# A linear-attention and mixture-of-experts layer: the fold in four groups, and the closing steps of the attention pass written out with VectorE doing their small work

**Profile.** One profiled execution on the slowest core, in us unless ns is written; L12 is line 12 of the kernel. 1 busy time (PEld: TensorE's weight loads), 2 busy tenths in 40 slices (PEclk: granted clock), 3 DMA queues, 4 the chain that ended last, 5 costly groups with the idle time before them and its releaser, 6 DMA issues.

```text
span 2463.3 us, 64597 instructions
## 1 busy us (share of the span) xinstructions
PE 2234.5 (91%) x11850; PEld 1922.4 (78%) x11851; DVE 1487.0 (60%) x4836; ACT 1237.6 (50%) x2643; POOL 956.6 (39%) x1128
## 2 busy tenths in 40 slices
PE   7999799999989999995698999989999898989980
PEld 5887488888858888884588988878889787978970
DVE  4555467777767777775555555565554555555546
ACT  3344456666655666663344454555444544454433
POOL 1212015555525555556333333333334333333432
PEclk9999899999999999997799999999999999999995
DMA  3234102333333333333897888888777777777767
GB/s 121 85 120 126 61 26 100 120 118 116 126 127 115 129 108 118 119 130 129 251 225 186 184 205 177 189 197 177 149 154 140 187 154 154 140 170 147 139 110 294
DMA packets 165230, 358.64 MB, mean 146 GB/s; under 512 B 21168, under 2 KB 21168, under 8 KB 165040
## 3 DMA queue, kind: packets, MB, share of 16 engines
q0 software_dynamic: 60512, 144.74, 28.4%
q1 hardware_dynamic: 91216, 173.89, 23.3%
q10 hardware_dynamic: 13440, 39.33, 4.8%
HBM read 178.21 MB, written 179.66 MB: 145 GB/s over the span
## 4 chain that ended last, share of the span: by engine, by line
PE 38%; issue 4%; DMA 3%; ACTq 3%; ACT 2%; DVE 1%; POOL 1%; DVEq 1%; SPq 0%; POOLq 0%
PE bank L465 7%; PE bank L467 6%; PE bank L466 6%; PE bank L456 4%; PE bank L482 3%; PE bank L486 2%; PE bank L475 2%; PE bank L484 2%; PE bank L483 2%; PE bank L485 2%; DMA LATE<-w_in 1%; DMA RAW<-w_in 1%; ACTq L325 1%; POOL sorted_rows L1525 1%; ACT WB L333 1%
## 5 line engine op out<-in xcount | busy, mean ns | idle before, releaser
L1459 POOL DMA_INDIRECT moe_sum<-Y,aidx x276 | 432.1, 1565 | 783.6 <-DMA moe_sum<-Y,aidx 404.0
L929 PE MATMUL bank<-WB,XH 128*128 128x512 f32 x1536 | 477.3, 392 | 0.0
L465 PE MATMUL bank<-WB,XL 128*128 x1104 | 399.5, 362 | 0.0
L467 PE MATMUL bank<-WB,XH 128*128 x1104 | 373.9, 339 | 0.0
L466 PE MATMUL bank<-WB,XH 128*128 x1104 | 372.3, 337 | 0.0
L929 PEld LDWEIGHTS bank<-WB,XH 128*128 128x128 f32 x1536 | 290.7, 189 | 58.3 <-issue 0.5
L929 PE MATMUL bank<-WB,XL 128*128 128x512 f32 x768 | 316.0, 411 | 10.4 <-DVE XL L1241 10.4
L929 PE MATMUL bank<-WB,SH 128*128 128x512 f32 x1024 | 317.3, 391 | 0.0
L709 DVE SCALAR_TENSOR_TENSOR BIG<-BIG,bank x276 | 95.9, 347 | 357.1 <-ACT BIG L527 270.5
L1525 POOL DMA_INDIRECT sorted_rows<-BIG,pos x256 | 265.7, 1038 | 94.6 <-issue 94.6
L527 ACT ACTIVATE BIG<-bank x276 | 91.4, 331 | 346.2 <-PE bank L467 320.3
(11 more groups left out here) (215 smaller groups left out, 4266.8 us busy)
## 6 DMA issues: line engine op xcount, KB each, us to landing
BIG<-sorted_rows SPq DMA_DIRECT2D x278, 274.0 KB
Y<-x_in SPq DMA_DIRECT2D x64, 256.0 KB, 2.8
RAW<-w_in ACTq DMA_DIRECT2D x15, 768.0 KB
LATE<-w_in ACTq DMA_DIRECT2D x15, 768.0 KB
sorted_rows<-BIG SPq DMA_DIRECT2D x33, 274.0 KB
moe_sum<-LATE SPq DMA_DIRECT2D x34, 256.0 KB, 3.0
LATE<-x_in SPq DMA_DIRECT2D x32, 256.0 KB
RAW<-wo_in SPq DMA_DIRECT2D x16, 512.0 KB, 3.5
```

The lines of the kernel that those rows point to most:

```text
L465: nc.tensor.matmul(eu[s][:, 0:UP], XL[:, s, k, :], wh, start=k == 0, stop=False)
L467: last = nc.tensor.matmul(eu[s][:, 0:UP], XH[:, s, k, :], wl, start=False, stop=k == KC - 1)
L929: last = nc.tensor.matmul(ps, w, m, start=start and i == 0, stop=stop and i == len(terms) - 1)
L1459: nc.gpsimd.indirect_dma_start(acc_dram[:, :], bass.IndirectOffsetOnAxis(aidx[:, s:s + 1], 0), rows, None, compute_op=ALU.add).then_inc(s_ ...
```

**Starting point.**

- time, median of 3 runs: 2469.23 us (2468.17 to 2470.07)
- the profiled execution: its time, its span: 2465.01 us, 2463.3 us
- busy: PE, DVE, ACT, POOL: 91%, 60%, 50%, 39%
- mean granted TensorE clock: 0.962 of full speed
- PE busy, 251.0 to 271.0 us / granted clock: 14.72 of 20.0 us / 0.84
- PE busy, 271.0 to 295.5 us (the first fold) / granted clock: 17.49 of 24.5 us / 0.93
- PE busy, 708.0 to 732.5 us (the second fold) / granted clock: 17.29 of 24.5 us / 0.93
- PE busy, 1135.8 to 1200.7 us (closing steps and tables) / granted clock: 16.94 of 64.9 us / 0.59
- POOL busy, 1135.8 to 1200.7 us: 40.14 of 64.9 us

**Reference program.**

```python
x = x + layernorm(attn(layernorm(x)))            # x: (2, 2048, 512) f32
x = x + layernorm(moe(layernorm(x)))

def attn(h):                                     # 16 heads, 4 kv heads, head size 128
    q, k, v = h @ Wq.T + bq, h @ Wk.T + bk, h @ Wv.T + bv
    sq, sk = elu(q) + 1, elu(k) + 1
    kv = einsum('bhsd,bhse->bhde', sk, v)        # one 128x128 matrix per kv head and batch
    norm = einsum('bhsd,bhd->bhs', sq, sk.sum(axis=2))
    return (einsum('bhsd,bhde->bhse', sq, kv) / (norm[..., None] + 1e-6)) @ Wo.T

def moe(x):                                      # 32 experts, 8 per token, inner size 192
    weights, idx = top_k(softmax(x @ wg.T), 8)
    weights = weights / weights.sum(-1)
    return sum over the 8 of weights * ((silu(x @ w1[e]) * (x @ v1[e])) @ w2[e])
```

**Change tried.** The fold is cut into four groups of four heads, and group g follows quarter g of the first tile instead of all sixteen heads following quarter 3. kv is turned ahead of quarter 0, each batch has a place of its own for it, and the PSUM banks of the fold are the output's two for batch 0 and the q banks in turn for batch 1. The closing steps are written out as `drain` functions for ScalarE and VectorE, and GpSimd's is shorter: there the residual add, all of the norms but the power, the page flags and the page notes go to VectorE, and GpSimd keeps the powers, the padding and the sends. Conversion of expert 0's low weights moves into the table part on VectorE; expert 1's high weights are converted ahead of the load of expert 2.

```diff
+        def fold_bank(b, h):
+            return po[h % 2][:, :] if b == 0 else pq[(h // GROUP + 1 + h) % 2][:, :]
...
@@ moe_act
+            for piece in range(len(PIECES)):
+                weights_high(act, 1, 1, 1, piece)
             act.wait_ge(s_elo, 1)
             load_weights(act, 2, 0)
-            for piece in range(len(PIECES)):
-                weights_high(act, 1, 1, 1, piece)
@@ moe_dve
             settled()
+            for piece in range(len(PIECES)):
+                weights_low(dve, 0, 0, 0, piece)
             steps = TILES // 4
@@ TensorE
-            def fold(b):
-                pe.wait_ge(s_xl, TILES + BATCH_TILES * b + 2)
+            def fold_turn(b):
+                pe.wait_ge(s_xl, TILES + BATCH_TILES * b + 1)
                 for h in range(KV_HEADS):
                     last = nc.tensor.transpose(pt[:, h * P:(h + 1) * P], kvs[b][:, h, 0:HEAD_DIM], ident[:, :])
                 last.then_inc(s_kt, 1)
+            def fold_group(b, g):
                 pe.wait_ge(s_ktc, b + 1)
-                pe.wait_ge(s_zq, 64 * b + 4)
-                for h in range(HEADS):
+                for i in range(GROUP):
+                    h = g * GROUP + i
+                    if b and i < 2:
+                        pe.wait_ge(s_zq, 4 * BATCH_TILES * b + g + i)
                     if h >= 2:
                         pe.wait_ge(s_mlo, HEADS * b + h - 1)
...
-                    nc.tensor.matmul(pq[h % 2][:, :], kvt[:, h // GROUP, :], raw2[h // 2 % 2][:, (h % 2) * HID:(h % 2 + 1) * HID],
+                    nc.tensor.matmul(fold_bank(b, h), kvt[b][:, h // GROUP, :], raw2[h // 2 % 2][:, (h % 2) * HID:(h % 2 + 1) * HID],
                                      start=True, stop=True).then_inc(s_m, 1)
-                pe.wait_ge(s_mlo, HEADS * (b + 1))
...
+                        if fixed and c == 0 and t in (0, BATCH_TILES):
+                            fold_turn(b)
...
+                        if fixed and b and 0 < j - 4 * BATCH_TILES <= CHUNKS:
+                            pe.wait_ge(s_mlo, HEADS + GROUP * (j - 4 * BATCH_TILES))
...
-                    if fixed and c == 3 and t in (0, BATCH_TILES):
-                        fold(b)
+                    if fixed and t in (0, BATCH_TILES):
+                        fold_group(b, c)
+                        if c == 3:
+                            pe.wait_ge(s_mlo, HEADS * (b + 1) if b == 0 else HEADS + GROUP)
@@ ScalarE (turned, row_norm, exps, row_out: the steps of b_body, now functions)
+            def drain():
+                last = TILES - 1
+                turned(last - 1)
+                row_norm(last, 1)
+                exps(last - 1)
+                turned(last)
+                act.wait_ge(s_q, 4 * TILES)
+                for piece in range(len(PIECES)):
+                    weights_high(act, 0, 0, 0, piece)
+                exps(last)
+                row_out(last - 1, 0)
+                row_out(last, 1)
@@ VectorE (pages_needed, note_pages: as GpSimd had them; place_rows: the last third of place)
+            def rstd(slot, s_in, s_mid, s_out, n, s_used):
+                wait(dve, s_used, n - 1)
+                dve.wait_ge(s_in, n)
+                stand(dve)
+                nc.vector.tensor_scalar(ve[:, slot:slot + 1], mv[:, slot, 1:2], NORM_EPS, None, ALU.add).then_inc(s_mid, 1)
+                dve.wait_ge(s_mid, 2 * n)
+                stand(dve)
+                nc.vector.tensor_scalar(nmr[:, slot:slot + 1], mv[:, slot, 0:1], rs[:, slot:slot + 1], -1.0, ALU.mult,
+                                        ALU.mult).then_inc(s_out, 1)
+            def drain():
+                last = TILES - 1
+                def second_norm(t, s):
+                    dve.wait_ge(s_on, t + 1)
+                    dve.wait_ge(s_xres[s], (t - s) * 8 + 16)
+                    nc.vector.tensor_tensor(XRES[:, s, :], XRES[:, s, :], on, ALU.add).then_inc(s_x2, 1)
+                    dve.wait_ge(s_x2, t + 1)
+                    mean_var(XRES[:, s, :], 2, s_2bs, s_2mv, t + 1, s_2rs)
+                    rstd(2, s_2mv, s_2ve, s_2rs, t + 1, s_row)
...
+                scaled_low(4 * TILES - 2, 0)
+                list_places(last - 3, 0)
+                second_norm(last - 1, 0)
+                scaled_low(4 * TILES - 1, 1)
+                note_pages(dve, last - 3, 0)
+                last_pages(last - 3)
+                route(last - 2, 1)
+                take_pages(last - 2)
+                dve.wait_ge(s_o, 4 * TILES)
+                mean_var(po[1][:, :], 1, s_obs, s_omv, TILES, s_ors)
+                rstd(1, s_omv, s_ove, s_ors, TILES, s_on)
+                give_pages(last - 2, 1)
+                give_rows(last - 2, 1)
+                second_norm(last, 1)
+                route(last - 1, 0)
+                take_pages(last - 1)
+                give_pages(last - 1, 0)
+                give_rows(last - 1, 0)
+                route(last, 1)
+                take_pages(last)
+                give_pages(last, 1)
+                give_rows(last, 1)
@@ GpSimd
             def drain():
                 last = TILES - 1
-                residual(last - 1, 0)
-                rstd(2, s_2mv, s_2ve, s_2rs, last, s_row)
-                note_pages(last - 3, 0)
-                send(last - 3, 0, 0, 3)
-                pages_needed(last - 2)
-                rstd(1, s_omv, s_ove, s_ors, last + 1, s_on)
...
-                send(last - 1, 0, 3, 8)
-                send(last, 1, 0, 8)
+                root(2, s_2ve, last)
+                send(last - 3, 0, 0, 5)
+                root(1, s_ove, TILES)
+                send(last - 3, 0, 5, TOP_K)
+                root(2, s_2ve, TILES)
                 set_pads()
+                send(last - 2, 1, 0, TOP_K)
+                send(last - 1, 0, 0, TOP_K)
+                send(last, 1, 0, TOP_K)
```

More of the change, by code:

```diff
@@ L124, in layer @@
         kvs = [t[:, :].rearrange("p (h n) -> p h n", h=KV_HEADS) for t in (kvs0, kvs1)]
-        kvt = kvs0[:, 0:HID].rearrange("p (h n) -> p h n", h=KV_HEADS)
-        x2t = kvt
+        kvt = [t[:, 0:HID].rearrange("p (h n) -> p h n", h=KV_HEADS) for t in (kvs0, kvs1)]
+        x2t = kvt[0]
         ksumb = [RAW[:, 2048:2048 + HID], ksum1]
@@ L326, in load_weights, with pages_needed, note_pages @@
                                   w2_in[bass.ds(e, 1), P:FFN, :].rearrange("a p n -> p (a n)")).then_inc(s_ewr[i], 16)
+        def pages_needed(eng, t):
+            eng.wait_ge(s_rk, 2 * t + 2)
+            wait(eng, s_used, t)
+            wait(eng, s_plist, 2 * t)
+            wait(eng, s_notep, t)
+            stand(eng)
+            eng.tensor_scalar(need[:, :], carry[:, :], 0.0, None, ALU.is_gt).then_inc(s_need, 1)
+        def note_pages(eng, t, s):
+            eng.wait_ge(s_page, t + 1)
+            wait(eng, s_pst, 16 * t)
+            wait(eng, s_pages, t)
+            eng.tensor_tensor(pages[:, :], pages[:, :], need[:, :], ALU.add).then_inc(s_plist, 1)
+            eng.tensor_tensor(plist[:, :, 1], page[:, s, :], need[:, :], ALU.mult).then_inc(s_notep, 1)
+            eng.wait_ge(s_plist, 2 * t + 1)
+            eng.wait_ge(s_notep, t + 1)
+            eng.tensor_tensor(plist[:, :, 0], pages[:, :], need[:, :], ALU.mult).then_inc(s_plist, 1)
         def weights_high(act, e, q, i, piece):
@@ L1140, in _, with fold_turn, fold_group @@
             kv_out(1)
-            def fold(b):
+            def fold_turn(b):
                 act.wait_ge(s_kt, b + 1)
-                nc.scalar.activation(kvt[:, :, :].rearrange("p h n -> p (h n)"), pt[:, :], ACT.Copy).then_inc(s_ktc, 1)
-                for h in range(HEADS):
+                nc.scalar.activation(kvt[b].rearrange("p h n -> p (h n)"), pt[:, :], ACT.Copy).then_inc(s_ktc, 1)
+            def fold_group(b, g):
+                for h in range(g * GROUP, (g + 1) * GROUP):
                     act.wait_ge(s_m, HEADS * b + h + 1)
-                    nc.scalar.activation(m_hi[:, h * HID:(h + 1) * HID], pq[h % 2][:, :], ACT.Copy).then_inc(s_mhi, 1)
+                    nc.scalar.activation(m_hi[:, h * HID:(h + 1) * HID], fold_bank(b, h), ACT.Copy).then_inc(s_mhi, 1)
@@ new lines, in turned, with row_norm, exps @@
+            def turned(t):
+                act.wait_ge(s_rt, t + 1)
+                wait(act, s_lgt, t)
+                nc.scalar.activation(x2t[:, :, :].rearrange("p k n -> p (k n)"), pr[:, :], ACT.Copy).then_inc(s_x2t, 1)
+            def row_norm(t, s):
+                act.wait_ge(s_2rs, t + 1)
+                nc.scalar.activation(row[:, s, :], XRES[:, s, :], ACT.Identity, bias=nmr[:, 2:3], scale=rs[:, 2:3]).then_inc(s_row, 1)
+            def exps(t):
+                act.wait_ge(s_nmx, t + 1)
+                act.wait_ge(s_ix, t + 1)
+                nc.scalar.activation(ex[:, :], lg[:, :], ACT.Exp, bias=negmax[:, 0:1]).then_inc(s_ex, 1)
@@ L1149, in b_body, with row_out @@
+            def row_out(t, s):
+                wait(act, s_sc[s], (t - s) * 64)
```

(81 more changed lines are left out.)

**Effect.** New time over old: 0.996, so close to no change.

The changed kernel takes 2454.97 us (median of 9 executions, 2444.64 to 2461.78), the kernel before, beside it, 2464.90 us (9 executions, 2461.40 to 2470.07). The ratio is 0.996 with a 95% interval of 0.9943 to 0.9977: faster by 6 to 14 us, where 28 us were forecast. The profiled execution took 2454.20 us.

What follows compares the result with a forecast made beforehand. TensorE was taken to bound the kernel, but to wait at both folds and in the closing steps, where the chain runs through GpSimd. 11 + 7.5 + 9.5 = 28 us gave 2441 us, range 2431 to 2455 us.

Steps and rivals of the forecast that it cites:

- Second fold: Fold from 708.1 to 733.2 us: of 9 us of TensorE waiting, 7.5 us come back; q banks are shared, so less is hidden.
- First fold: Fold from 265.7 to 295.55 us: of 13 us waiting, 11 us come back, Wo loads and evacuations running under q matmuls.
- Closing steps: GpSimd's 32 sends: only pads and powers, some 4 us, stay between them, so the last goes out about 9.5 us earlier.
- The other step: Closing steps: the page table shortens too and should be ready at about the time at which the sends land.
- What was gained ahead of the experts: Folds and closing steps, ahead of the experts: their summed 28 us were taken off the whole time, giving 2441 us.
- The other way that was named: Closing steps: ScalarE copies tile 30's row late, sends stop, expert 2's weights delay first tiles; about 2475 us, slower 0.03.

**Why the prediction was right in direction and wrong in size.**

The prediction held that the kernel becomes faster, by 28 us: 11 us at the first fold, 7.5 us at the second and 9.5 us in the closing steps. Measured are 10 us (ratio 0.996, 0.9943 to 0.9977). The main cause of what was measured is the grouped fold: put into the kernel before by itself it gives a ratio of 0.9957 (0.9941 to 0.9974), 2453.2 against 2462.7 us, as much as the whole change. The new closing steps by themselves give 0.9982 (0.9959 to 1.0005), which cannot be told from nothing.

- **Second fold, forecast 7.5 us: about as forecast.** The output after it starts 13.6 us earlier, 7.5 us more than after the first; counted between routing matmuls it is 6.7 to 8.7 us, by the profile of the old fold that is compared. Between groups TensorE has q matmuls and outputs to do, and the fold's own waits are down to 0.56 to 0.88 us a group.
- **First fold, forecast 11 us: 6.1 us, of which 4.7 us lasted.** The step that failed is that the loads of Wo and the evacuations of the banks would both run under the q matmuls between the groups, so that 2 of 13 us of waiting are left. The loads do: the four waits for Wo of the old first fold are gone. The evacuations do only in part: 8.3 us of waits for them are left. ScalarE works in program order, and in tile 0 it stands at the previous quarter's scale, waiting for VectorE's norm, when the next group's banks are full: it reached the second group's at 264.43 us, after matmuls issued at 261.06 us. TensorE waited 2.8, 1.5 and 2.0 us inside the last three groups, and behind the longest wait its granted clock was 0.50: four matmuls took 3.49 us where they take 1.98 us. It was 0.54 again for 3.6 us after the fold, which cost the other 1.4 us; with the fold alone the clock was 1.00 there. That the last q matmul of the old order ended at 265.7 us was misread: it is a transpose that ended then, and the last q matmul ended at 264.0 us. The step that failed does not hang on this.
- **Closing steps, forecast 9.5 us: 4.5 us in the profiled execution, and nothing that can be told from zero in the medians.** The step that failed is that only pads and powers, some 4 us, would stay between GpSimd's sends. From the first to the last send it is 49.2 us, not 43. Besides the pads and a power there is an interval of 3.19 us instead of 1.27 us after the first send, a wait of 1.79 us until VectorE delivers the variance, and one of 3.29 us before tile 31's sends. VectorE, which now makes what the sends need, stands still there between its own short operations. The other step, that the page table is ready at about the time at which the sends land, held in four of the six profiles with the new steps, this one included. In the other two the longer stalls fell into the table and it ended last. One has TensorE's waits between experts left out (results written instead of added, nothing loaded or converted from expert 2 on): there the table ended at 1185.92 us, 18 us after the last send was issued. The other has 128 empty instructions put into VectorE's program: there it ended 15 us after the last send. How late it ends seems to vary from execution to execution: without the waits between experts four executions of the changed kernel spread over 14 us, and four of the kernel before over 2.5 us. What stops VectorE is not known.
- **What was gained ahead of the experts was taken to arrive whole at the end: that is not settled.** In the first profiles the changed kernel is 18.1 us ahead at the experts' first turn and 11.5 us at the end. Three further pairs of profiles, which differ from the first only in the expert part, have it 15.6, 14.9 and 5.8 us ahead at the first turn, so 18.1 us is the largest of four and their mean is 13.6 us. The expert part was 7.0 us longer at the same idle time in the first pair, with TensorE's granted clock lower behind the waits between experts: one minus the clock, summed, is 38 us against 27 us. With an eighth of the weights loaded and with results written instead of added the changed kernel's part is also longer, by 8.6 and 5.3 us; with those waits left out both parts take 1084 us. But a second profile of the changed kernel's expert code, with 128 empty instructions far ahead of it, has 1190.0 us where the first has 1193.7 us and the kernel before 1186.7 us. Whether the change shifts the odds there or these are chance is open.
- **The other way that was named did not occur.** It was that ScalarE copies tile 30's row too late and the sends stop for it. The copy is done at 1143.8 us, and tile 30's sends begin at 1146.53 us, without a gap. Expert 2's weights were not waited for either: ScalarE begins to convert them at 1185.09 us, 18 us after their loads were issued, and does not wait for a transfer.

**What to carry to other kernels.**

When work is moved off the engine that ends a stage, sum up the chain of the engine that takes it as well: here GpSimd had less to do, but its sends then waited for VectorE, and in two of six profiles VectorE's table ended the stage, some 8 and 11 us later than the sends alone would have (an estimate from the last send and its landing). Work slotted between other work is hidden only if every engine that must finish it is free then; here a full bank waited for ScalarE's place in its own program, not for ScalarE's average load. And a gain of half a per cent ahead of a long part that varies by as much needs each half of the change measured alone, and more than one profile: the first pair showed 18.1 us at the experts' first turn, a later one 5.8 us, and the medians show 10 us at the end.

**What the runs showed of the hardware.**

The spread between executions of one kernel goes in good part with the granted clock. Of 14 executions of the kernel before on one chip the fastest took 2448.09 us at a mean granted clock of 0.966, the slowest 2470.52 us at 0.959; 0.007 of 2460 us is 17 of these 22 us, as an estimate. It does not hold for each one: 2465.02 us came at 0.964. In windows of 2.5 us of the expert part the clock is mostly 1.00, and it falls to 0.50 for a few us behind some waits of TensorE between experts: in the kernel before it is 0.50 from 1339.5 to 1342.0 us, after TensorE had been idle for 4.40 us. Not every such wait is followed by a fall (12 of some 30 in the kernel before, 13 of some 27 in the changed one), and not the same ones in each profile. The Trainium skill (TensorE: Matmul & The Clock Gate, Part 1: The HAM clock gate) says that the array's clock is gated to 1.2 or 2.4 GHz by how busy it has been. The trace agrees, with 0.50 and 1.00 granted.

VectorE stood still for 1.6 to 4.3 us at a time between dependent small operations of its own, with no releaser that the profile knows, while GpSimd's indirect sends, one every 1.27 us, were under way. It did so in all six profiles that have the new closing steps, at tile 31's steps and the table, and in none of the five with the old ones; the cause was not found.
